# Max tiles over 128 consecutive queries, and the row of maxima reordered by the transfers

## What was changed

The query tile of a max step takes 128 consecutive queries in place of every fourth of 512. Partition p and column j of `m_hi` then hold query 128 j + p of the half in place of query 4 p + j, and each column of 128 four-byte pieces is moved by a transfer of its own. The counts of the semaphore follow.

```diff
             def max_rows(m, half):
                 sp.wait_ge(m_done, 2 * m + half + 1)
                 for h in range(2):
-                    sp.dma_start(raw(q_row[64 * h + 2:64 * h + 3, m % 2, half * HALF:(half + 1) * HALF]),
-                                 raw(m_hi[:, half, h, :])).then_inc(m_row[half], 16)
+                    for j in range(4):
+                        qs = slice(half * HALF + j * 128, half * HALF + (j + 1) * 128)
+                        sp.dma_start(raw(q_row[64 * h + 2:64 * h + 3, m % 2, qs]), raw(m_hi[:, half, h, j:j + 1]),
+                                     allow_slow_non_contiguous=True).then_inc(m_row[half], 16)
...
-                    queries = q_hi[hs, s, half * HALF:(half + 1) * HALF].rearrange("p (q j) -> p j q", j=4)[:, j, :]
+                    queries = q_hi[hs, s, half * HALF + j * 128:half * HALF + (j + 1) * 128]
                     last = nc.tensor.matmul(mxp[:, h, :], queries, k_hi[hs, s, c * HALF:(c + 1) * HALF], start=True, stop=True)
...
                 if kt == 0:
-                    pe.wait_ge(m_row[half], 32 * (n + 1))
+                    pe.wait_ge(m_row[half], 128 * (n + 1))
...
-                    need(dve, m_row[half], 32 * m)
+                    need(dve, m_row[half], 128 * m)
```

## The computation

```python
AC = jnp.einsum('bqhd,bkhd->bhqk', q + u, k)
BD = jnp.einsum('bqhd,khd->bhqk', q + v, kr)
prob = jax.nn.softmax((AC + BD) * inv_sqrt_d, axis=-1)
vec = jnp.einsum('bhqk,bkhd->bqhd', prob, val).reshape(b, s_len, H * DH)
```

## The kernel as it stood

| | |
|---|---|
| Time, median of 3 runs | 3950.23 us (3942.34 to 3950.97) |
| Profiled execution | 3948.22 us, span 3946.4 us |
| TensorE matmul (PE) busy | 3557.5 us, 90% |
| TensorE weight load (PEld) busy | 1957.7 us, 50% |
| VectorE (DVE) busy | 2354.2 us, 60% |
| GpSimd (POOL) busy | 1886.0 us, 48% |
| ScalarE (ACT) busy | 1658.8 us, 42% |
| Chain that ended last | PE 66%, DVE 14%, ACT 6%, issue 3%, POOL 2%, DMA 1% |

### Its profile

The page is one execution under the profiler, slowest core; times in us unless marked ns, Lnnn a source line. Parts: engine busy times, 40 slices in busy tenths (PEclk is TensorE's granted clock), DMA queues, the critical chain, the costliest instruction groups (busy, mean ns, idle before and its releaser), DMA issues.

```text
span 3946.4 us, 52231 instructions
## 1 busy us (share of the span) xinstructions
PE 3557.5 (90%) x18144; PEld 1957.7 (50%) x18144; DVE 2354.2 (60%) x6082; ACT 1658.8 (42%) x2151; POOL 1886.0 (48%) x1479
## 2 busy tenths in 40 slices
PE   5988999799988999789996999889997999979998
PEld 4764554455534555355543555345553555445553
DVE  6875665466645666456654666556664566546664
ACT  4763443344433444244433444334442444334442
POOL 2234655156533566155541565335661555526652
PEclk8999999899998999999998999989998999989999
DMA  3231110211102110211103111021102111021110
GB/s 117 65 119 43 48 41 5 96 37 38 35 26 93 37 38 19 80 49 44 36 3 118 38 37 36 25 93 38 38 19 83 42 47 36 5 95 37 40 34 19
DMA packets 191231, 192.23 MB, mean 49 GB/s; under 512 B 49036, under 2 KB 158736, under 8 KB 189936
## 3 DMA queue, kind: packets, MB, share of 16 engines
q1 hardware_dynamic: 181464, 154.29, 13.2%
q10 hardware_dynamic: 9504, 34.61, 2.2%
HBM read 148.67 MB, written 38.60 MB: 47 GB/s over the span
## 4 chain that ended last, share of the span: by engine, by line
PE 66%; DVE 14%; ACT 6%; issue 3%; POOL 2%; DMA 1%; SPq 0%; ACTq 0%; POOLq 0%; DVEq 0%
PE pv L498 20%; PE sc L484 15%; PE mxp L467 10%; DVE junk L935 8%; PE pj L454 8%; PE pj L505 3%; ACT probs L724 2%; ACT q_hi L704 2%; PE sc L614 2%; PE pv L599 2%; POOL acc L1053 2%; PE pj L599 2%; DVE acc L952 1%; DVE q_lo L926 1%; PE sc L587 1%
## 5 line engine op out<-in xcount | busy, mean ns | idle before, releaser
L935 DVE CUSTOM_DVE_ANT_0 junk<-mxp,c_all 128x512 f32<-128x512 f32 x2048 | 1329.9, 687 | 664.4 <-PE mxp L467 661.9
L1053 POOL TENSOR_TENSOR acc<-acc,probs 128x512 f32<-128x512 f32 x1024 | 1322.7, 1297 | 818.9 <-DVE acc L952 459.3
L724 ACT ACTIVATE probs<-sc 128x1024 f32<-128x1024 f32 x1024 | 998.6, 1024 | 841.6 <-PE sc L484 826.3
L498 PE MATMUL pv<-probs,v_slot 128*64 128x512 f32 x4096 | 990.0, 605 | 0.0
L467 PE MATMUL mxp<-k_hi,q_hi 64*128 64x512 f32 x2048 | 579.2, 558 | 145.6 <-DVE mx L935 89.6
L467 PEld LDWEIGHTS mxp<-k_hi,q_hi 64*128 64x128 f32 x2048 | 321.1, 306 | 555.3 <-DVE mx L935 249.0
L1046 POOL TENSOR_TENSOR acc<-probs 128x512 f32<-128x512 f32 x256 | 323.6, 1286 | 551.2 <-ACT probs L724 551.2
L952 DVE TENSOR_TENSOR acc<-acc,probs 128x512 f32<-128x512 f32 x512 | 404.7, 790 | 130.1 <-ACT probs L724 105.0
L498 PEld LDWEIGHTS pv<-probs,v_slot 128*64 128x64 f32 x4096 | 249.1, 136 | 424.9 <-issue 350.6
L484 PE MATMUL sc<-q_hi,k_hi 64*128 64x512 f32 x2048 | 416.3, 399 | 43.2 <-DMA q_row<-m_hi 43.2
L484 PE MATMUL sc<-q_row,k_row 64*128 64x512 f32 x2048 | 412.4, 393 | 0.0
(11 more groups left out here) (198 smaller groups left out, 3571.6 us busy)
## 6 DMA issues: line engine op xcount, KB each, us to landing
c_all<-c_scratch SPq DMA_DIRECT2D x128, 512.0 KB, 4.9
v_scratch<-big ACTq DMA_DIRECT2D x64, 512.0 KB, 2.6
v_slot<-v_scratch SPq DMA_DIRECT2D x64, 512.0 KB, 4.1
big<-route_scratch SPq DMA_DIRECT2D x8, 1024.0 KB, 7.2
w_raw<-in_W_qkv SPq DMA_DIRECT2D x64, 128.0 KB, 2.2
w_raw<-in_W_r SPq DMA_DIRECT2D x64, 64.0 KB, 2.1
big<-in_W_qkv SPq DMA_DIRECT2D x8, 512.0 KB, 3.9
w_o<-in_W_o SPq DMA_DIRECT2D x8, 512.0 KB, 6.5
```

Of the source, the lines that this page charges most:

```text
L498: last = nc.tensor.matmul(pv[64 * h:64 * h + 64, :], v_slot[:, s, kt, 64 * h:64 * h + 64], probs[:, step % 4, h, :], start=(kt == 0), stop ...
L724: nc.scalar.activation(probs[:, step % 4, :, :], sc[:, r:r + 2, :], ACT.Exp, scale=SCALE).then_inc(exp_done, 1)
L935: nc.vector.tensor_tensor_reduce(junk[:, h, :], mxp[:, h, :], c_all[:, s, h, c * HALF:(c + 1) * HALF], -1.0, 3.0e38, ALU.add, ALU.min, mx[ ...
L1053: nc.gpsimd.tensor_tensor(acc[:, half, h, :], acc[:, half, h, :], probs[:, step % 4, h, :], ALU.add).then_inc(add_done[half][h], 1)
```

## Measured

New time over old: 1.0467, so slower.

The kernel after takes 4129.53 us (median of 4 runs, 4123.33 to 4143.11) against 3949.03 us before (also of 4 runs): a ratio of 1.0467, 95% interval 1.0447 to 1.0487, so 180 us slower. The profiled execution took 4127.85 us, with a span of 4126.1 us and a mean granted clock of 0.944 (before: 0.959).

What follows compares the result with a forecast made beforehand. The prediction took TensorE, busy 90% of the span, to set the pace in the attention stages. Waits of 112 + 27 us less 77 us gained made +62; with some 15 us off it forecast 3997 us, range 3890 to 4070.

Steps and rivals of the forecast that it cites:

- price of the wait: TensorE before a head pair's scores: the late row costs idle time, 112 us plus 27 us, with some 15 us taken off.
- The gain of the tiles: Max steps: consecutive weights save about 0.11 us where the load is exposed, 1.2 us per head pair, 77 us in all.
- The wait for the first half's row: Before all scores of a pair: the eighth transfer lands about 2 us late, 56 x 2 = 112 us.
- 27 us more in the first pairs: First pair of each of the 8 stages, where TensorE already waits 43.2 us in all: 3.4 us more each.
- the short stretch that the prediction read: Transfers around 1404 us in the trace: issues of 0.56 us each, the second landing 2.4 us after its issue.
- The deduction: Taken off the sum of +62 us: some 15 us, since the wait lets the other engines catch up.
- The second half: Row of the second half: some 7 us from its maxima to its scores, so its transfers just about keep up.
- The way to the other side: If a four-byte transfer issues in about 0.3 us, the row is in time: about 3875 us; chance of faster 0.25.

## Looking back

### Why the prediction was wrong

The prediction forecast slower, by 47 us to 3997 us; the kernel became 180 us slower. The main cause of the outcome is that SyncE issues eight transfers one after the other where it issued two, so that TensorE waits for the row of maxima ahead of every head pair, 173.8 us in all where it waited 43.2; and beside the idle time TensorE's clock falls, which makes the same matmuls 106 us longer busy. With the eight transfers alone, at the old tiles, the kernel took 4149.39 us against 3951.95. The step of the prediction that failed is its price of the wait: idle time alone, with nothing for the clock, and 15 us taken off besides.

- **The gain of the tiles was right.** Forecast were 77 us from the shorter weight loads. With the consecutive tiles and the old two transfers the kernel took 3875.80 us against 3951.95, 76 us less. A load fell from 306 to 185 ns. The two orders read the same 64x128 numbers; only the distance of neighbours differs, 16 bytes or 4. The Trainium skill, page "SBUF — State Buffer", section "Door 1: The DMA port swizzle", says that reading again from the same 16-byte line runs at full bandwidth and that each step to a new line costs a penalty; it gives no size. The trace agrees in direction, at 306 against 185 ns. Beside the eight transfers the same tiles are worth only 20 us (4149.39 to 4129.53).
- **The wait for the first half's row was right too.** A half is 512 queries, and the scores of a head pair begin with the first. Forecast were 56 waits of 2 us and 27 us more in the first pairs of the 8 stages, 139 us together. In the kernel after TensorE waits 173.8 us for it, 64 times, where it waited 43.2 us, 8 times: 130.6 us more. The 56 new waits are 2.04 us each (114.0 us). The first pairs wait less than was added for them, 16.6 us more in place of 27, the longest wait having grown from 6.2 to only 7.7 us. Two sizes behind the forecast were off and cancelled, which was luck: an issue takes 0.60 us, not 0.56, and a landing 2.0 us from the start of its issue, not the 2.4 us of the short stretch that the prediction read. From the first issue to the eighth landing that makes 6.4 us (the median), close to the prediction's 3.9 + 2.4.
- **The term that was missing is the clock.** The sum priced the wait by its idle time alone. From the kernel with the new tiles and the old two transfers to the one with the whole change the span grows by 253.9 us (3872.2 to 4126.1). TensorE's idle time, span less busy, gives 147.4 of it (422.9 to 570.3), and its busy time 106.5 (3449.3 to 3555.8), with the same matmuls. After a wait of 2.65 us a stretch ran at a granted clock of 0.50, the 1.2 GHz level, for over 4 us, and was back at full speed in the window that begins 6.3 us after the wait's end.
- **Where the clock fell.** In the kernel after such a fall stands behind 27 of the 56 new waits and at the same places of the kernel before behind none. Worked out from the mean granted clocks, the lower clock withholds 231 us in the kernel after ((1 - 0.944) x 4126.1) and 120 us in the one with the tiles alone ((1 - 0.969) x 3872.2). Of these 111 us more, about 47 lie in the 5 us behind the new waits and 35 in two stage ends that ran at half rate for 38.8 us in place of 21.4; the rest, under 30 us, lies behind the waits of the first pairs and of the second halves and between the stages. Such slow stage ends stand only in the three kernels with eight transfers and idle waits (5 of their 24 stage ends); what sets them off stays open. With matmuls without use run in the wait the busy time without them is 3456 us, no new wait has a fall behind it, no stage end is slow, and the kernel takes 4090.88 us. The Trainium skill, page "TensorE: Matmul & The Clock Gate", section "HAM oscillation — how this bites in real kernels", describes that form of loss, waits for data after which TensorE runs throttled. The trace agrees in kind, with 0.50 after the wait; the waits of the page's example are about 3 to 5 us long, the new ones here 1.8 to 2.8 us, and about half of them already cost clock.
- **The deduction had the wrong sign.** The prediction took off 15 us because the wait would let the other engines catch up. No run shows such a return: the two parts of the change, alone -76 and +197 us, make +180 together, 59 us more than their sum. With shorter max steps the scores are reached earlier and wait longer for the same row (162.1 us with the old tiles, 173.8 with the new), and the clock falls more often (behind 10 of the 56 new waits with the old tiles, behind 27 with the new).
- **The second half did not keep up everywhere.** The prediction left some 7 us from the second half's maxima to its scores and put its wait at nothing. In the kernel after its scores wait 25.5 us in 26 of the 64 pairs, where the kernel before has no such wait; each of these waits ends 0.09 us after the landing of the half's last transfer. Eight, one near the end of each stage, take 1.96 to 2.50 us, the others 0.2 to 1.3 us.
- **The way to the other side, faster at 3875 us, needed issues of 0.3 us.** Other transfers of the queue do take that (0.26 us at the median for those into `k_row`, in the kernel before); these took 0.60. The time that it named is what the tiles reach without the additional transfers, 3875.80.

Summed up from the profiled executions, with 3946.4 us before: the tiles -74, the wait for the first half +130, the second half +25, the clock +106; that makes 4134, and the span is 4126.1. The 8 us between them are waits elsewhere that became shorter, such as TensorE's for VectorE in the max steps (132.3 to 126.0 us).

### What to carry to other kernels

When a transfer is cut into several, count the issues: they stand one behind the other on the issuing engine, and what matters is when the last one lands against when its consumer needs it. With eight transfers of 16-byte pieces in place of 4-byte ones the issues took as long, the last landing came 0.3 us sooner, and the kernel took 4059.26 us in place of 4129.53. Where the consumer is TensorE, price a new wait by its idle time and by matmuls that then run at a lower clock; here that made the loss 254 us where idle time alone was 147. And test the two parts of such a change apart: the tiles alone made the kernel 1.9% faster, and the transfers turned that into a loss. No run here issued the eight transfers from two engines, so how much of the wait that would save is not shown.

### What the runs showed of the hardware

- The issue of one of these transfers took about 0.60 us on SyncE, with 128 pieces of 4 bytes (601 ns) or 32 pieces of 16 (591 ns); the number of pieces showed clearly in the landing alone, 2.0 against 1.7 us. The Trainium skill, page "SBUF — State Buffer", section "The DMA setup-cost knee (why "@ 1 MiB" ≠ asymptote)", gives every transfer a fixed cost of about 2 us, mostly for completion. The trace agrees for the landing, counted from the start of the issue: a median of 2.0 us for the 512 bytes of each transfer of the kernel after as for the 2 KB of each before; but the landings overlap, and the issues do not.
- Eight issues take 4.98 us at the least, and up to 6.15 us. Of the 128 groups of the kernel after, 41 took more than 5 us, and in 27 of these one issue took over a microsecond (1.36 us in the chain shown). What lengthens that one issue stays open.
- The length of a wait alone did not settle whether the clock had fallen at its end: after one of 1.86 us the first pair of score matmuls took 0.79 us, after one of 2.66 us it took 0.50.
- The clock fell without a wait just before it, too: two stage ends of the kernel after ran at a granted clock of 0.50 for 37.4 us, with TensorE busy all the time.
